# Attention and quantised FFN on eight cores: FFN weights quantised with input channels on partitions, first QKV columns multiplied by token tiles

**Profiler page.** The page is one execution under the profiler, slowest core; times in us unless marked ns, Lnnn a source line. Parts: engine busy times, 40 slices in busy tenths (PEclk is TensorE's granted clock), DMA queues, the critical chain, the costliest instruction groups (busy, mean ns, idle before and its releaser), DMA issues.

```text
span 647.7 us, 9384 instructions; the slowest of 8 cores (637.9 to 647.7 us)
## 1 busy us (share of the span) xinstructions
PE 605.3 (93%) x3380; PEld 301.0 (46%) x3380; DVE 316.5 (49%) x489; ACT 239.9 (37%) x492; POOL 43.9 (7%) x82
## 2 busy tenths in 40 slices
PE   1889999999999999999999999979999979999992
PEld 2844444444444444444444555545555424444442
DVE  3572545434544431001001456658887635788566
ACT  2773033132322230100101666747777223454331
POOL 0010100000000011111100100000000000000001
PEclk9899999999999999999999999979999999999998
DMA  8999979999999999999842999999999991332313
GB/s 246 276 165 212 177 175 229 215 251 223 217 222 240 241 162 175 169 153 154 134 66 58 163 143 158 166 240 248 221 208 202 302 302 32 97 131 98 97 66 130
DMA packets 88974, 116.02 MB, mean 179 GB/s; under 512 B 69089, under 2 KB 69089, under 8 KB 85217
## 3 DMA queue, kind: packets, MB, share of 16 engines
q1 hardware_dynamic: 77698, 75.51, 45.3%
q0 software_dynamic: 10944, 39.85, 38.4%
q10 hardware_dynamic: 288, 0.07, 0.0%
HBM read 109.12 MB, written 23.08 MB: 204 GB/s over the span
## 4 chain that ended last, share of the span: by engine, by line
PE 82%; SPq 8%; DMA 5%; DVE 1%; issue 1%; ACT 1%; POOLq 0%; DVEq 0%; POOL 0%; ACTq 0%
PE pF L799 51%; PE pF L885 15%; PE pF L862 10%; SPq L260 5%; DMA kq<-kq_spill 2%; DMA neg<-neg 2%; SPq L250 2%; PE pF L914 1%; DMA xr<-x_res 1%; PE pH L829 1%; PE pH L786 1%; PE pF L843 1%; PE pF L819 1%; DVE cols L538 1%; PE pF L820 1%
## 5 line engine op out<-in xcount | busy, mean ns | idle before, releaser
L799 PE MATMUL pF<-aT,wqb 128*128 128x512 bf16 x1536 | 334.1, 379 | 0.9 <-DVE aT L550 0.9
L799 PEld LDWEIGHTS pF<-aT,wqb 128*128 128x128 bf16 x1536 | 149.5, 98 | 178.7 <-issue 1.2
L862 PE MATMUL pF<-wpq,qT 128*128 128x512 bf16 x512 | 121.5, 383 | 0.0
L885 PE MATMUL pF<-kq,xqT 128*128 128x512 bf16 x496 | 107.5, 379 | 5.7 <-DMA kq<-kq_spill 4.5
L885 PEld LDWEIGHTS pF<-kq,xqT 128*128 128x128 bf16 x496 | 48.3, 98 | 64.9 <-issue 7.1
L862 PEld LDWEIGHTS pF<-wpq,qT 128*128 128x128 bf16 x512 | 48.3, 99 | 48.2 <-issue 1.9
L435 ACT ACTIVATE Ebuf<-pF,cols 128x128 bf16<-128x128 f32 x128 | 45.3, 367 | 32.8 <-DVE cols L600 29.0
L562 DVE CAST vT<-pF 128x512 bf16<-128x512 f32 x16 | 11.0, 689 | 80.8 <-PE pF L799 80.8
L351 POOL DMA_DIRECT2D wqb<-wqkv x48 | 26.1, 543 | 297.8 <-PE pF L799 262.3
L562 DVE CAST kT<-pF 128x512 bf16<-128x512 f32 x16 | 11.1, 691 | 63.0 <-PE pF L799 63.0
L663 DVE SCALAR_TENSOR_TENSOR tt<-pF,cols,bqb 128x512 f32<-128x512 f32 x31 | 23.2, 749 | 37.7 <-PE pF L885 37.5
(11 more groups left out here) (68 smaller groups left out, 474.4 us busy)
## 6 DMA issues: line engine op xcount, KB each, us to landing
wqb<-wqkv POOLq DMA_DIRECT2D x48, 512.0 KB, 8.4
wkf<-wkT SPq DMA_DIRECT2D x16, 1024.0 KB, 8.4
xbuf<-x_att SPq DMA_DIRECT2D x8, 1024.0 KB, 18.6
kr_spill<-kqr SPq DMA_DIRECT2D x16, 512.0 KB, 11.3
wpq<-wp POOLq DMA_DIRECT2D x16, 512.0 KB, 9.9
xr<-x_res SPq DMA_DIRECT2D x8, 1024.0 KB, 8.4
out<-xr SPq DMA_DIRECT2D x7, 1024.0 KB, 4.3
kq_spill<-kst POOLq DMA_DIRECT2D x12, 512.0 KB, 8.0
```

The lines of the kernel that those rows point to most:

```text
L799: mm = tn.matmul(pF[QBANK[j]][:, :], wqb[e % NW][:, 128 * c:128 * (c + 1)], aT[:, 8192 * h + 512 * c: 8192 * h + 512 * (c + 1)], start=(c ...
L862: mm = tn.matmul(pF[SLOTB[f % 3]][:, :], sT[:, 2048 * b + 128 * m: 2048 * b + 128 * (m + 1)], wpq[u][:, 512 * m:512 * (m + 1)], start=(m = ...
L885: mm = tn.matmul(pF[y % 4][:, :], xqT[:, 2048 * k + 128 * c: 2048 * k + 128 * (c + 1)], w[:, c, :, :], start=(c == 0), stop=(c == NC - 1))
```

**Timings so far.**

| what | value |
|---|---|
| time before | 658.7 us, median of 2 runs (644.88 to 672.52) |
| profiled execution | 649.23 us |
| its span, slowest core | 647.7 us (cores: 637.9 to 647.7) |
| PE busy | 605.3 us (93%) |
| DVE, ACT busy | 316.5 us, 239.9 us |
| chain that ended last | PE 82%, SyncE's queue 8%, DMA 5% |
| 0 to 32.3 us (norm, transposes) | PE busy 16.58 us |
| 32.3 to 53.4 us (first QKV jobs) | PE busy 17.71 of 21.10 us |
| 53.4 to 366 us (QKV jobs) | PE busy 311.76 of 312.60 us, DVE 101.70 us |
| DVE, one reduction of a weight tile; one QKV evacuation | 2.28 us; 0.69 us |
| 640 to 647.7 us (tail) | PE busy 0 us |

**Task.**

```python
x = x + attn(layernorm(x))
x = x + ffn(layernorm(x))

def attn(x, w_qkv, w_proj):          # DIM 2048, 16 heads of 128
    q, k, v = split(x @ w_qkv.T)     # attention runs over the 16 heads of one token
    att = softmax(einsum('bnid,bnjd->bnij', q, k) * 128 ** -0.5)
    out = einsum('bnij,bnjd->bnid', att, v).transpose(0, 2, 1, 3).reshape(B, N, D)
    return out @ w_proj.T

def ffn(x, kernel, bias):            # kernel: 2048 inputs x 2048 outputs
    xq = fake_quant(x, 8, axis=-1)
    kq = fake_quant(kernel, 8, axis=0)   # one scale for each output column
    y = relu(xq @ kq + fake_quant(bias, 8, axis=-1))
    return fake_quant(y, 8, axis=-1)

def fake_quant(x, bits, axis):
    scale = max(abs(x), axis) / 127
    return round(x / scale) * scale
```

**Patch.** The host hands over the FFN weights in another layout, so that a tile has 128 input channels on partitions. The maximum for each output column then runs across partitions: VectorE reduces over the 16 chunks, transposes in 32x32 blocks, reduces again, gathers the four partition groups with small copies, and spreads scale and reciprocal back into rows with a copy and another transpose. A multiplication by a broadcast row stands before ScalarE's rounding, and the last step multiplies by a row. A tile gets four QKV jobs instead of three. The spill is in the layout that the FFN reads, so the 16 DMA transposes and 12 stores fall away, and the first quarter of the weights is loaded early. The `xr` loads go to ScalarE's queue. The `wp` loads start three columns later, at 36, and part of them wait for the last spill.

At the start, the first four QKV columns are multiplied in pieces of one to four token tiles, as the tiles are evacuated; three runs of dummy matmuls between the transposes become two, and ScalarE's and VectorE's order changes with it.

```diff
-PREP0 = 10
+PREP0, PREPN = 10, 4
...
-    return j % 5 if j < NQ - 10 else j % 3
+    if j < 2 * HEADE:
+        return 4 + j % 2 if j < HEADE else j - HEADE
+    return (j - 4) % 5 if j < NQ - 10 else j % 3
...
-    wkf = [A(f"wkf{i}", [128, 2048], F32, offset=98304 + 8192 * i)
+
+
+    wkf = [A(f"wkf{i}", [128, 2048], F32, offset=163840 + 8192 * i)
            for i in range(2)]
-    kqr = [A(f"kqr{i}", [128, 2048], BF16, offset=114688 + 4096 * i)
+    kqr = [A(f"kqr{i}", [128, 2048], BF16, offset=155648 + 4096 * i)
            for i in range(2)]
+    kM = A("kM", [128, 128], F32, offset=204800)
+    kMT = A("kMT", [128, 128], F32, offset=205312)
+    kE = A("kE", [128, 256], F32, offset=205824)
+    kRow = A("kRow", [128, 256], F32, offset=206848)
+    kSm = A("kSm", [128, 32], F32, offset=207872)
...
-                inc(sync.dma_start(d_kr[128 * ft:128 * (ft + 1), :],
-                                   kqr[ft % 2][:, :]), f"kSp{ft % 2}", 16)
-
-            sync.wait_ge(S_("kSp0"), 128)
-            sync.wait_ge(S_("kSp1"), 128)
+                u, f4 = ft // 4, ft % 4
+                inc(sync.dma_start(
+                    d_kq[128 * u:128 * (u + 1), 2048 * f4:2048 * (f4 + 1)],
+                    kqr[ft % 2][:, :]), f"kSp{ft % 2}", 16)
...
+            def kq_load(u):
+                if u == 0:
+                    sync.wait_ge(S_("kSp0"), 128)
+                    sync.wait_ge(S_("kSp1"), 128)
                     sync.wait_ge(S_("qMM"), NJ)
...
+                else:
+                    sync.wait_ge(S_("pMM"), 28 + u)
...
+            for b in range(5):
+                v_transpose(b)
+            kq_load(0)
+            l_transpose(0)
...
-                if e < 3:
-                    g.wait_ge(S_(f"xL{2 * e + 2}"), 16)
-                elif e == 3:
-                    g.wait_ge(S_("xL7"), 16)
+                if e < 5:
+                    g.wait_ge(S_(f"xL{e + 2}"), 16)
                 if e >= NW:
                     g.wait_ge(S_("qMM"), JIDX[(e - NW, 1)] + 1)
                 wq_load(e)
-                if 33 <= e < 45:
-                    wp_load((e - 33) // 4, (e - 33) % 4)
+                if 36 <= e < 48:
+                    u, i = (e - 36) // 4, (e - 36) % 4
+                    if u == 1 and i == 2:
+                        g.wait_ge(S_("kSp0"), 128)
+                        g.wait_ge(S_("kSp1"), 128)
+                    wp_load(u, i)
...
+            def xres_load(b):
+
+                s.wait_ge(S_("tS"), 4 * b + 4)
+                s.wait_ge(S_(f"vT{b}"), 16)
+                inc(s.dma_start(
+                    xr_tile(b), d_xres[128 * b:128 * (b + 1), :].rearrange(
...
+            norm(4)
+            q_evac(1)
             for t in range(4, NT):
-                norm(t)
-                if t >= 5:
-                    at_evac(t - 1)
-            at_evac(NT - 1)
-            for j in range(NQ):
+                at_evac(t)
+                if t < NT - 1:
+                    norm(t + 1)
...
+                if sl < NG and sl % 4 == 3:
+                    xres_load(sl // 4)
...
+                w3 = wkf[ft % 2].rearrange("p (c n) -> p n c", c=NC)
+                h = inc(v.reduce_max(kM[:, :], w3, AX.X,
                                      apply_absolute_value=True), "vS")
                 wt(v, h)
-                scale_of(cc(C_KA[ft % 2]), cc(C_KS[ft]), cc(C_KR[ft]), "kSc")
+                h = inc(v.transpose(kMT[:, :], kM[:, :]), "vS")
+                wt(v, h)
+                h = inc(v.tensor_reduce(
+                    kSm[:, 0:4], kMT.rearrange("p (j n) -> p j n", j=4), AX.X,
+                    ALU.max), "vS")
+                wt(v, h)
+                for q in range(1, 4):
+                    h = inc(v.tensor_copy(kSm[0:32, 4 * q:4 * q + 4],
+                                          kSm[32 * q:32 * q + 32, 0:4]), "vS")
+                wt(v, h)
+                h = inc(v.tensor_reduce(
+                    kSm[0:32, 16:20],
+                    kSm[0:32, 0:16].rearrange("p (q j) -> p j q", q=4), AX.X,
+                    ALU.max), "vS")
+                wt(v, h)
+                h = inc(v.tensor_scalar(kSm[0:32, 20:24], kSm[0:32, 16:20], Q,
+                                        GUARD, ALU.mult, ALU.max), "vS")
+                wt(v, h)
+                h = inc(v.reciprocal(kSm[0:32, 24:28], kSm[0:32, 20:24]), "vS")
+                wt(v, h)
+                for q in range(1, 4):
+                    h = inc(v.tensor_copy(kSm[32 * q:32 * q + 32, 20:28],
+                                          kSm[0:32, 20:28]), "vS")
+                wt(v, h)
+                h = inc(v.tensor_copy(
+                    kE.rearrange("p (j n) -> p j n", j=8),
+                    kSm[:, 20:28].unsqueeze(2).broadcast_to([128, 8, 32])),
+                    "vS")
+                wt(v, h)
+                return inc(v.transpose(kRow[:, :], kE[:, :]), "vS")
+
+            def row_of(i):
+                return kRow[:, 128 * i:128 * (i + 1)].unsqueeze(1).broadcast_to(
+                    [128, NC, 128])
+
+            def k_mult(ft, h):
+                wt(v, h)
+                w3 = wkf[ft % 2].rearrange("p (c n) -> p c n", c=NC)
+                inc(v.tensor_tensor(w3, w3, row_of(1), ALU.mult), "kSc")
 
             def k_quant(ft):
                 v.wait_ge(S_("kZ"), ft + 1)
                 if ft >= 2:
                     v.wait_ge(S_(f"kSp{ft % 2}"), 16 * (ft // 2))
-                inc(v.tensor_scalar(kqr[ft % 2][:, :], wkf[ft % 2][:, :], MAGIC,
-                                    cc(C_KS[ft]), ALU.subtract, ALU.mult), "kQ")
+                inc(v.scalar_tensor_tensor(
+                    kqr[ft % 2].rearrange("p (c n) -> p c n", c=NC),
+                    wkf[ft % 2].rearrange("p (c n) -> p c n", c=NC), MAGIC,
+                    row_of(0), ALU.subtract, ALU.mult), "kQ")
...
+            q_evac(0)
+            stats(5)
+            at_evac(4)
+            stats(6)
+            at_evac(5)
+            q_evac(2)
+            stats(7)
+            at_evac(6)
+            at_evac(7)
...
+            def q_tiles(j, t0, t1):
+
+                e, h = JOBS[j]
+                tn.wait_ge(S_(f"wL{e % NW}"), 16)
+                if t0 == 0 and QPREV[j] is not None:
+                    wait_job_evac(tn, QPREV[j])
+                tn.wait_ge(S_("aEvV"), 4 * h + t1)
+                tn.wait_ge(S_("aEvS"), 4 * h + t1)
+                for c in range(NC):
+                    c0 = 8192 * h + 512 * c
+                    mm = tn.matmul(pF[QBANK[j]][:, 128 * t0:128 * t1],
+                                   wqb[e % NW][:, 128 * c:128 * (c + 1)],
+                                   aT[:, c0 + 128 * t0:c0 + 128 * t1],
+                                   start=(c == 0), stop=(c == NC - 1))
+                if t1 == 4:
+                    inc(mm, "qMM")
...
-            for t in range(4):
+            for t in range(3):
                 a_transpose(t)
-                warm(32 if t < 3 else 4)
-            for j in range(NQ):
-
-
-                if j == 0 or j == HEADE:
-                    tn.wait_ge(S_("aEvV"), 4 if j == 0 else NT)
-                q_part(j, 0, 8)
-                if j == 0 or j == HEADE:
-                    tn.wait_ge(S_("aEvS"), 4 if j == 0 else NT)
-                q_part(j, 8, NC)
-                if j < 4:
-                    a_transpose(4 + j)
+                if t < 2:
+                    warm(32)
+
+            q_tiles(0, 0, 3)
+            a_transpose(3)
+            q_tiles(0, 3, 4)
+            q_tiles(1, 0, 4)
+            a_transpose(4)
+            for e in range(2):
+                q_tiles(HEADE + e, 0, 1)
+            q_tiles(2, 0, 4)
+            q_tiles(HEADE + 2, 0, 1)
+            a_transpose(5)
+            for e in range(3):
+                q_tiles(HEADE + e, 1, 2)
+            q_tiles(3, 0, 4)
+            q_tiles(HEADE + 3, 0, 1)
+            q_tiles(HEADE + 3, 1, 2)
+            for t in range(2, 4):
+                a_transpose(4 + t)
+                for e in range(4):
+                    q_tiles(HEADE + e, t, t + 1)
+            for j in range(2 * HEADE, NQ):
+                q_part(j, 0, NC)
```

More of the change, by code:

```diff
@@ L62, in build_program @@
     d_wp = nc.dram_tensor("wp", [512, 8192], F32, kind="ExternalInput").ap()
-    d_wkT = nc.dram_tensor("wkT", [D, D], F32, kind="ExternalInput").ap()
+    d_wk = nc.dram_tensor("wk", [D, D], F32, kind="ExternalInput").ap()
     d_bias = nc.dram_tensor("bias", [1, D], F32, kind="ExternalInput").ap()
@@ L67, in build_program @@
     d_out = nc.dram_tensor("out", [NL, D], F32, kind="ExternalOutput").ap()
-    d_kr = nc.dram_tensor("kr_spill", [D, D], BF16).ap()
     d_kq = nc.dram_tensor("kq_spill", [512, 8192], BF16).ap()
@@ L110, in build_program @@
     zb = A("zb", [128, 2048], F32, offset=8192)
-    kst = [A(f"kst{i}", [128, 2048], BF16,
-             offset=16384 + 4096 * i if i < 4 else 200704) for i in range(5)]
     qx = A("qx", [128, 2048], BF16, offset=196608)
@@ L125, in build_program @@
```

(97 more changed lines are left out.)

**Predicted.** The prediction took TensorE to bound the kernel, busy 311.76 of 312.60 us in the QKV jobs. It summed 649.2 - 7 - 1 + 3 = 644 us, shaded to 643 for the lower of two times, range 633 to 659.

**After the run.** The kernel now needs 2.5% more time.

The changed kernel takes 664.18 us (median of 12 runs); the kernel before takes 651.07 us (median of 10). The ratio is 1.0251, with a 95% interval of 1.022 to 1.0283: slower by 2.5%, some 16 us. The profiled execution took 665.01 us.

The account below looks back on a forecast made before the run.

Parts of the forecast that it names:

- 7 us gained in the attention slots: Attention slots: without the weights' DMA transposes and with `xr` on another queue, 5 us of waiting and about 2 of clock go.
- 1 us at the FFN's weights: Before the FFN: weights come 10.74 us late behind a transpose of activations; that order stays, so 0 to 1 us gained.
- 3 us lost at the start: Start: pieces wait 1 us for each of five tiles' evacuations, tile 4's statistics come later; early jobs done at 67 to 72 us.
- A tile has four jobs (14 us) for an estimated 11 us.: QKV jobs: VectorE's work per weight tile (three 2.28 us passes, two 0.69 us evacuations, small steps) fits within TensorE's four jobs.
- the strongest way to a slower time: QKV evacuations or columns held up 1 us on each of 16 tiles, start 5 us later: about 663 us; slower: chance 0.12.
- an overlap of loads: QKV jobs, in the slower case: weight tiles overlapping `wp` loads help hold evacuations or columns up 1 us a tile.

**Why the prediction was wrong.**

It forecast 643 us, from 7 us gained in the attention slots, 1 us at the FFN's weights and 3 us lost at the start. The kernel took 664.18 us, by the ratio 1.0251 times the kernel before, some 16 us more. The main cause of the slowdown is VectorE in the QKV jobs: with the new layout it needs 14.85 us for a weight tile, and TensorE's four jobs beside it take 13.97 us together. With the product of tile and row alone left out, 2.29 us of VectorE's work a tile, the kernel took 650.95 us, ratio 1.0029: about 14 of the 16 us. The start costs 7 to 8 us beside it. By the medians over the eight cores the two make the first attention scores 21.7 us later; the slots behind them give back 2.4 us by the medians, and 8.0 us on the slowest core of each profile, which had lost most there before.

- **"A tile has four jobs (14 us) for an estimated 11 us."** This step failed, and it decided the result. VectorE's longer chain had been named in the strongest way to a slower time (663 us, 1 us lost on each of 16 tiles and a start 5 us later), but the estimate left 3 us to spare. That rival's time came out almost exactly, which is in part luck: there were seven late evacuations and not 16, and the rest came from late columns. In the estimate, three passes were taken at 2.28 us like the old reduction, which left 2.8 us for the small steps. Two passes came at 2.29, but the reduction over the strided tile took 3.65. The small steps took 3.85 us, a chain of 13 instructions. And 1.57 us of waiting for ScalarE's rounding had no place in the sum at all: VectorE takes its work in order, and its timeline shows nothing done in that gap, so a wait in its chain is as good as work. On the same 2,048 fp32 elements the old last step, a scalar for each partition, took 1.28 us and the new ones with a tensor as second operand 2.29. The Trainium skill ("VectorE: DVE Perf Modes", section "Mode 2×_2P") states that fp32 operations with a scalar can run at twice the rate, those with two tensors not; these rows agree.
- **A surplus of 0.9 us a tile became 14 us in two ways.** At first TensorE did not feel it: its first wait for VectorE ended at 232.2 us. I take it that the five PSUM banks, over which the jobs rotate, held the lag until then. From there on seven evacuations came late (6.5 us). The lateness also delayed the last spill of weights. GpSimd's queue waited 22.8 us for that spill, with the last QKV columns behind it: another 5.3 us of waits, and the clock fell to a mean of 0.96 there (16 matmuls behind the longest wait took 5.30 us, 3.61 later). With that wait and its loads put behind the columns the kernel took 658.06 us, and no wait for columns was left. The prediction had named an overlap of loads, but not a queue that stands in a wait.
- **The start, forecast at 3 us, costs 7 to 8.** With the old start put back the kernel took 657.58 us, ratio 1.0126. The mechanism was right (narrow pieces wait for their own tile's evacuation, and tile 4's statistics come after tile 3's); the term was too small. There are five waits of 1.25 us and one of 3.0, not five of 1, and the first eight jobs ended at 76.5 us on the profiled core, 74.6 on the median one, not 67 to 72. The clock at its low level under the first piece (5.28 us instead of 2.76) adds little: with a third dummy run in front, the time did not change (663.85 us).
- **The 7 us of the attention slots are there, but hardly in the time.** On the slowest core of the profile before, the slots up to the FFN took 169.1 us, and 161.1 on every core after, so the stall by the weights' transposes did go. Moving the residual loads to ScalarE's queue alone does not remove it: the kernel before with that one edit took 659.36 us, and VectorE stood 10.09 us for an activations' transpose on the same queue. But two other cores had 161.1 us before the change too, and the median core gains 2.4. With the old start put back, the product left out and the loads put behind the columns, all at once, what is left of the change took 646.97 us, ratio 0.9975 (0.9939 to 1.0012): no measurable gain. There the median core's slots took 1.4 us less than before, and its FFN 2.0 us more. The step that failed is taking the stall of the slowest core in one profile for a gain of the kernel's median.
- **The FFN's weights behind a transpose of activations: right.** The order stayed, and so did the wait (3.5 us after, 4.5 before, with 11.00 us of that queue in the chain).

What stays open: how the loss of the start splits between the waits and the new order of the engines, and why the FFN took longer when those three edits were made at once.

**What to carry to other kernels.**

An engine that works beside the bottleneck has a budget for each period, and it must be summed from rows of the same form: strided or two-tensor passes, the chain of small steps, and the waits inside its order. An estimate that leaves little to spare is no proof: here 11 us were estimated in a period of 14, and 14.85 were needed. Then look at what hangs on the engine's lateness, above all a queue that waits for its result with urgent loads behind. Before a stall in the profile is counted as a gain, look at whether the other cores have it.

**What the runs showed of the hardware.**

- VectorE's maximum over 2,048 fp32 elements a partition took 2.28 us in one contiguous run and 3.65 us as 128 groups of 16 elements, 512 bytes from one element to the next. Stride and grouping were not tried apart.
- In the kernel after, TensorE stood still from 23.6 to 25.8 us at a granted clock of 1.00 and was back at work when the clock fell at 26.2 us to 0.50, the lower of its two levels; it stayed there until about 36 us. 16 matmuls of 384 columns took 5.28 us there, and 2.76 us at the high level with a third dummy run in front.
- Transposes through DMA stand one behind the other on their queue: single pieces of SyncE's queue in the chain of waits took up to 12.39 us in the kernel before and up to 9.91 us with `xr` moved. What waits for a later transpose stops with it, also on another engine: with `xr` moved, VectorE stood 10.09 us.
